# Recurrence biases placed in PSUM by ScalarE, tile transposes moved, GpSimd's increments removed

## The edit

The bias product leaves each step's bank. The biases are loaded as 128 equal rows, and ScalarE copies them into the bank (seed), for the first three banks at the start, and for step t + 3 in its list of step t: before the hh casts where step t has a tile, behind them where it has none. The matmuls then add to what stands in the bank; the first warm-up matmuls run on the three banks once. The products of step 0 now wait for two seeds. In steps with a coming tile, its transposes stand directly behind those of h on TensorE, its hs_hi cast behind the hh casts and the seed on ScalarE, and its hs_lo behind hl on VectorE. GpSimd no longer increments a semaphore of its own before each scatter, and waits for the rows and slots only at the first scatter of a group. Lines that only declare semaphores are left out.

```diff
@@ -116,9 +116,7 @@
         whr = sb("whr", [P, KC, HW])
         whr_hi = sb("whr_hi", [P, KC, HW], F32R)
         whr_lo = sb("whr_lo", [P, KC, HW], F32R)
-        bias2 = sb("bias2", [2, HW])
-        bias_hi = sb("bias_hi", [2, HW], F32R)
-        b_parts = sb("b_parts", [P, HW], F32R)
+        bias = sb("bias", [P, HW])
         two_ones = sb("two_ones", [P, P], F32R)
         we_hi = [sb(f"we_hi{k}", [P, E * D], F32R) for k in range(KC)]
         we_lo = [sb(f"we_lo{k}", [P, E * D], F32R) for k in range(KC)]
@@ -224,9 +221,8 @@
         whr_lo_ready = sem("whr_lo_ready")
         wx_hi_ready = sem("wx_hi_ready")
         wx_lo_ready = sem("wx_lo_ready")
-        b_hi_ready = sem("b_hi_ready")
-        b_lo_ready = sem("b_lo_ready")
-        b_ready = sem("b_ready")
+        bits_set = sem("bits_set")
+        seeded = sem("seeded")
         we_hi_ready = sem("we_hi_ready")
         we_ready = sem("we_ready")
         be_hi_ready = sem("be_hi_ready")
@@ -387,9 +383,10 @@
 
             def scatter_rows(r, t):
                 v, use, s = unit(t)
-                pool.wait_ge(slots_ready, r + 1)
-                pool.wait_ge(xn_in[v], (use + 1) * 16)
-                pool.sem_inc(pool_go, 1)
+                if t == members(r)[0]:
+
+                    pool.wait_ge(xn_in[v], (use + 1) * 16)
+                    pool.wait_ge(slots_ready, r + 1)
                 pool.indirect_dma_start(
                     out=srt[:, :], out_offset=bass.IndirectOffsetOnAxis(ap=slot[:, t:t + 1], axis=0),
                     in_=rows[v][:, s, :], in_offset=None).then_inc(scat[v], 16)
@@ -423,17 +419,21 @@
             first = xT[0, :, :].rearrange("p (k n) -> p k n", k=KC)
             act.dma_start(xg[0][:, :, 0:P], first[:, :, 0:P]).then_inc(x_first_in, 16)
             act.dma_start(whr[:, :, :].rearrange("p k n -> p (k n)"), WhR).then_inc(whr_in, 16)
-            act.dma_start(bias2[:, :], b2).then_inc(b_in, 16)
+            act.dma_start(bias[:, :], b2).then_inc(b_in, 16)
             act.wait_ge(warm_ready, 2)
             nc.scalar.activation(warm[:, 1:2], warm[:, 0:1], ACT.Tanh)
 
-
-            act.wait_ge(b_in, 16)
-            nc.scalar.copy(bias_hi[:, :], bias2[:, :]).then_inc(b_hi_ready, 1)
             act.wait_ge(wx_in, 16)
             nc.scalar.copy(wx_hi[:, :, :], wx[:, :, :]).then_inc(wx_hi_ready, 1)
-            act.wait_ge(b_lo_ready, 1)
-            nc.scalar.copy(b_parts[0:1, :], bias_hi[0:1, :].bitcast(F32)).then_inc(b_ready, 1)
+
+            def seed(t):
+
+                if t >= NA:
+
+                    act.wait_ge(h_ready, t - NA + 1)
+                    if t > NA:
+                        act.wait_ge(lg_ready, t - NA)
+                nc.scalar.copy(acc[t % NA][:, 0:HW], bias[:, :]).then_inc(seeded, 1)
 
             def x_high(u):
                 g, half = u // 2, u % 2
@@ -490,14 +490,25 @@
                 nc.scalar.copy(hs_hi[q % RP][:, :, :].rearrange("p k n -> p (k n)"),
                                turned[q][:, 0:D]).then_inc(t_hi, 1)
 
+            act.wait_ge(b_in, 16)
+            act.wait_ge(bits_set, NA)
+            for t in range(NA):
+                seed(t)
             x_high(1)
             for t in range(LAST):
                 if t < T:
                     tanh(t)
                 if 1 <= t <= T:
                     store_logits(t - 1)
+                if t in TILE_AT and t + NA <= T:
+                    seed(t + NA)
                 if t < T:
                     h_high(t)
+                if t not in TILE_AT and t + NA <= T:
+                    seed(t + NA)
+                q = TILE_AT.get(t + 1)
+                if q is not None:
+                    tile_high(q)
                 if t in X_HIGH:
                     x_high(X_HIGH[t])
                 if t - 1 in CHOOSE and t < T:
@@ -508,9 +519,6 @@
                     bias_high((t - 2) // 4)
                 if 4 <= t < 20 and t % 4 == 0:
                     bias_row((t - 4) // 4)
-                q = TILE_AT.get(t + 1)
-                if q is not None:
-                    tile_high(q)
                 if t == T:
                     exps(CHOOSE[T])
 
@@ -528,12 +536,9 @@
                 dve.wait_ge(v_chain, link(ins))
 
             V.memset(two_ones[:, :].bitcast(F32), 0.0).then_inc(zeros, 1)
-            V.memset(b_parts[:, :].bitcast(F32), 0.0).then_inc(zeros, 1)
-            dve.wait_ge(zeros, 2)
+            dve.wait_ge(zeros, 1)
             V.memset(two_ones[0:2, :].bitcast(F32), 1.0).then_inc(zeros, 1)
 
-            dve.wait_ge(b_hi_ready, 1)
-            V.tensor_tensor(b_parts[0:2, :], bias2[:, :], bias_hi[:, :].bitcast(F32), ALU.subtract).then_inc(b_lo_ready, 1)
             dve.wait_ge(whr_in, 16)
             V.tensor_copy(whr_hi[:, :, :], whr[:, :, :]).then_inc(whr_hi_ready, 1)
             dve.wait_ge(whr_hi_ready, 1)
@@ -698,6 +703,9 @@
             for t in range(LAST + 1):
                 if t < T:
                     h_low(t)
+                q = TILE_AT.get(t + 1)
+                if q is not None and t < T:
+                    tile_low(q)
                 if t in copy and t < T:
                     table_copy(copy[t])
                 if t in X_LOW:
@@ -726,7 +734,7 @@
                 if t == COPY[T] + 2:
                     table_skips()
                 q = TILE_AT.get(t + 1)
-                if q is not None:
+                if q is not None and t >= T:
                     tile_low(q)
                 q = TILE_AT.get(t)
                 if q is not None:
@@ -739,12 +747,7 @@
 
             def project_begin(t):
                 a, u, cols = acc[t % NA], t // 2, slice(t % 2 * P, (t % 2 + 1) * P)
-                if t >= NA:
-
-                    pe.wait_ge(h_ready, t - NA + 1)
-                    if t > NA:
-                        pe.wait_ge(lg_ready, t - NA)
-                mm(a[:, 0:HW], two_ones[:, :], b_parts[:, :], start=True)
+                pe.wait_ge(seeded, t + 1)
                 pe.wait_ge(xhi_ready, u)
                 mm(a[:, 0:D], x_hi[u % XP][:, 0, cols], wx_hi[:, 0, :])
                 mm(a[:, 0:D], x_hi[u % XP][:, 0, cols], wx_lo[:, 0, :])
@@ -764,8 +767,7 @@
                 n = slice(0, HW) if t < T else slice(D, HW)
                 a = acc[t % NA][:, n]
                 if t == T:
-                    pe.wait_ge(lg_ready, T - NA)
-                    mm(a, two_ones[:, :], b_parts[:, n], start=True)
+                    pe.wait_ge(seeded, T + 1)
                 for k in range(KC):
                     pe.wait_ge(hi_ready, KC * (t - 1) + k + 1)
                     mm(a, hh[:, k, :], whr_hi[:, k, n])
@@ -846,21 +848,23 @@
 
             pe.wait_ge(warm_ready, 1)
             for n in range(WARM):
-                mm(prk[:, :], idle[:, 0:P], idle[:, :], start=True, stop=True)
+                bank = acc[n] if n < NA else prk
+                last = mm(bank[:, :], idle[:, 0:P], idle[:, :], start=True, stop=True)
+                if n < NA:
+
+                    last.then_inc(bits_set, 1)
 
 
             pe.wait_ge(wx_in, 16)
             pe.wait_ge(x_first_in, 16)
+            pe.wait_ge(seeded, 2)
             for k in range(KC):
-                mm(acc[0][:, 0:D], xg[0][:, k, 0:P], wx[:, k, :], start=(k == 0))
+                mm(acc[0][:, 0:D], xg[0][:, k, 0:P], wx[:, k, :])
             pe.wait_ge(whr_in, 16)
             pe.wait_ge(h0_in, 16)
             for k in range(KC):
-                mm(acc[0][:, 0:D], h0[:, k, :], whr[:, k, 0:D])
-            pe.wait_ge(b_ready, 1)
-            pe.wait_ge(zeros, 3)
-            mm(acc[0][:, 0:D], two_ones[:, :], b_parts[:, 0:D], stop=True).then_inc(pre_ready, 1)
-            mm(acc[1][:, 0:HW], two_ones[:, :], b_parts[:, :], start=True)
+                last = mm(acc[0][:, 0:D], h0[:, k, :], whr[:, k, 0:D], stop=(k == KC - 1))
+            last.then_inc(pre_ready, 1)
             pe.wait_ge(xg_in[0], 16)
             for k in range(KC):
                 mm(acc[1][:, 0:D], xg[0][:, k, P:2 * P], wx[:, k, :])
@@ -873,6 +877,9 @@
             for t in range(LAST + 1):
                 if t < T:
                     turn_h(t)
+                coming = TILE_AT.get(t + 1)
+                if coming is not None:
+                    turn(coming)
                 if t + 2 < T:
                     project_end(t + 2)
                 busy = TILE_AT.get(t) is not None
@@ -884,11 +891,8 @@
                     overlaps()
                 if t < T:
                     recur_high(t + 1)
-                q = TILE_AT.get(t + 1)
-                if q is not None:
-                    turn(q)
-                if q is not None and q in FIRST:
-                    j = ROUND_OF[q]
+                if coming is not None and coming in FIRST:
+                    j = ROUND_OF[coming]
                     pe.wait_ge(tab_ready, j + 1)
                     upcoming = entries(pe, 1, j, 0, FIRST[j + 1] - FIRST[j], (E - 1) * D)
                 if t < T:
@@ -900,6 +904,7 @@
                 q = TILE_AT.get(t)
                 if q is not None:
```

(10 more changed lines are left out.)

## The computation

```python
xW = einsum('ntd,dh->nth', x, Wx) + b                  # N=128, T=64, D=H=256
h_t = tanh(h_{t-1} @ Wh + xW_t)                        # hs: (128, 64, 256)
logits = einsum('bsd,ed->bse', hs, router_w) + router_b # E=8
weights, top1 = max(softmax(logits)), argmax(softmax(logits))
y = (expert_w[top1] @ hs + expert_b[top1]) * weights
out = x + y
```

## Where the time went without the edit

| what | value |
|---|---|
| time, median of 3 runs | 239.91 us (239.8 to 240.91) |
| the profiled execution's own time | 240.08 us |
| its span in the trace | 237.9 us |
| mean granted TensorE clock | 0.963 |
| TensorE busy, of the span | 214.1 us (90%) |
| VectorE busy | 170.2 us (72%) |
| ScalarE busy | 107.9 us (45%) |
| GpSimd busy | 144.0 us (61%) |
| matmuls acc<-b_parts,two_ones of 264 columns | 63 |
| first product with h0 starts (the weights land) | 6.58 us |
| first tanh starts | 7.87 us |
| TensorE's busy time between 215 and 220 us, 220 and 238 us | 4.51 us, 2.42 us |

### Its profile

How to read it: one execution, slowest core, us unless ns; L and a number is a source line. 1 busy time by engine, 2 the same in 40 slices (tenths; PEclk the granted TensorE clock), 3 DMA queues, 4 the chain that set the end, 5 groups by cost and what they waited for, 6 DMA issues and landing times.

```text
span 237.9 us, 5968 instructions
## 1 busy us (share of the span) xinstructions
PE 214.1 (90%) x1748; PEld 200.4 (84%) x1748; DVE 170.2 (72%) x721; ACT 107.9 (45%) x396; POOL 144.0 (61%) x168
## 2 busy tenths in 40 slices
PE   7899999999999999999999999999997898999400
PEld 3789888798998999999999999999986788998300
DVE  1567777885886788778878887788799886887400
ACT  3577778655544536453645463544442133332000
POOL 8000543615747476767676767676767776777750
PEclk9999999999999999999999999999998599999955
DMA  6999998769989998998899879848967469997210
GB/s 205 417 372 384 389 387 276 236 211 259 412 277 324 353 309 292 306 405 287 279 331 390 249 261 292 335 165 264 369 193 290 153 221 388 323 309 219 82 49 0
DMA packets 31669, 66.98 MB, mean 282 GB/s; under 512 B 4241, under 2 KB 13077, under 8 KB 31510
## 3 DMA queue, kind: packets, MB, share of 16 engines
q1 hardware_dynamic: 22692, 40.52, 52.8%
q0 software_dynamic: 8528, 25.70, 27.7%
q10 hardware_dynamic: 420, 0.40, 0.6%
HBM read 38.75 MB, written 28.77 MB: 284 GB/s over the span
## 4 chain that ended last, share of the span: by engine, by line
PE 78%; DVE 5%; DMA 5%; issue 4%; POOL 2%; ACT 1%; ACTq 0%; DVEq 0%; POOLq 0%
PE acc L738 47%; PE py L738 17%; PE hTp L785 7%; PE tTp L825 4%; DMA out<-tile_out,tile_id 3%; POOL out L404 2%; DMA whr<-WhR 2%; PE prk L738 2%; DVE tile_out L690 1%; DVE hs_lo L678 1%; PE hTp L825 1%; DVE hl L554 1%; DVE scan L628 0%; ACT hh L460 0%; ACT hs_hi L490 0%
## 5 line engine op out<-in xcount | busy, mean ns | idle before, releaser
L393 POOL DMA_INDIRECT sorted_rows<-rows,slot x64 | 68.2, 1066 | 54.2 <-DVE slot L608 35.5
L404 POOL DMA_INDIRECT out<-tile_out,ring x55 | 54.5, 991 | 26.4 <-DVE tile_out L690 13.7
L554 DVE TENSOR_TENSOR hl<-hTp,hh 128x128 fp32r<-128x128 f32 x128 | 31.0, 284 | 16.5 <-ACT hh L460 16.1
L490 ACT CAST hs_hi<-tTp 128x256 fp32r<-128x256 f32 x52 | 19.4, 373 | 51.0 <-PE tTp L825 50.4
L460 ACT CAST hh<-hTp 128x128 fp32r<-128x128 f32 x128 | 27.8, 269 | 30.0 <-PE hTp L785 30.0
L738 PE MATMUL acc<-wx_lo,x_hi 128*128 128x256 f32 x124 | 40.0, 323 | 0.0
L738 PE MATMUL acc<-whr_hi,hh 128*128 128x264 f32 (+1 forms) x128 | 37.1, 310 | 0.5 <-ACT hh L460 0.5
L738 PE MATMUL acc<-whr_lo,hh 128*128 128x264 f32 (+1 forms) x128 | 33.9, 285 | 0.0
L690 DVE SCALAR_TENSOR_TENSOR tile_out<-py,ring 128x256 f32<-128x256 f32 x52 | 25.1, 483 | 11.6 <-PE py L738 10.4
L738 PE MATMUL acc<-wx_hi,x_hi 128*128 128x256 f32 x124 | 31.9, 280 | 0.0
L738 PE MATMUL acc<-whr_hi,hl 128*128 128x264 f32 (+1 forms) x128 | 29.6, 312 | 1.7 <-issue 1.2
(11 more groups left out here) (126 smaller groups left out, 503.5 us busy)
## 6 DMA issues: line engine op xcount, KB each, us to landing
ring<-sorted_rows SPq DMA_DIRECT2D x71, 264.0 KB, 4.7
rows<-x SPq DMA_DIRECT2D x16, 512.0 KB, 8.9
xg<-xT SPq DMA_DIRECT2D x15, 512.0 KB, 5.5
sorted_rows<-filler SPq DMA_DIRECT2D x8, 264.0 KB
ring<-weT SPq DMA_DIRECT2D x1, 2048.0 KB, 10.8
sorted_rows<-rows,slot POOLq DMA_INDIRECT x64, 5.7
out<-tile_out,ring POOLq DMA_INDIRECT x55, 4.4
xg<-xT SPq DMA_DIRECT2D x1, 384.0 KB, 5.4
```

Source lines behind the costliest of these rows:

```text
L393: pool.indirect_dma_start(out=srt[:, :], out_offset=bass.IndirectOffsetOnAxis(ap=slot[:, t:t + 1], axis=0), in_=rows[v][:, s, :], in_offse ...
L404: pool.indirect_dma_start(out=out_rows, out_offset=bass.IndirectOffsetOnAxis(ap=index, axis=0), in_=tile_out[q % RO][:, :], in_offset=None ...
L490: nc.scalar.copy(hs_hi[q % RP][:, :, :].rearrange("p k n -> p (k n)"), turned[q][:, 0:D]).then_inc(t_hi, 1)
L554: V.tensor_tensor(hl[:, k, :], hTp[k][:, 0:P], hh[:, k, :].bitcast(F32), ALU.subtract).then_inc(lo_ready, 1)
```

## On the chip

New time over old: 1.0079, so slower.

The change made the kernel slightly slower: 242.3 us (median of 10 runs) against 240.63 us (10 runs), a ratio of 1.0079 with a 95% interval of 1.0051 to 1.0108. All ratios here leave out executions that took over 1.5% more than the fastest of their kernel, which drops none of these ten, but four of the ten with the bias rows loaded first and one of the ten with the GpSimd part alone; every median is over all executions.

A forecast was written before the change was run, and what follows sets the result against it. TensorE was taken to pace the tile steps, recurrence latency the first 22 steps, and GpSimd's scatters the end. Terms -4.8 + 2.2 + 1 - 3 = -4.6 us gave 235.3 us, range 231 to 239.

The forecast's parts named there:

- the start: Kernel start: acc[0]'s first products wait for the bias load and two seeds, formerly under the weight load; about +1 us.
- GpSimd's increments: Last 22 scatters: if increments cost 0.1 to 0.2 of each 0.30 gap, removal saves 2 to 4 us; taken as 3.
- The missing bias product in tile steps: 40 tile steps before step 64, TensorE setting the pace: dropping a 0.12 us product from each saves about 4.8 us.
- ScalarE's seeds in early steps: Eight steps where two large casts fill ScalarE: each loses about 0.28 us to its seed, +2.2 us.
- The way to slower that the prediction called the strongest: Tile steps: seed ahead of hh casts delays 40 steps by 0.28 us, +11 us, about 246 us; any slowdown 0.07.

## Review

### Why the prediction was wrong

The prediction was 235.3 us, 4.6 us less than before; the kernel became 0.8% slower. Of the four terms of its sum two were right; the start, taken as 1 us, and GpSimd's increments, taken as 3 us, make up the miss.

- **The missing bias product in tile steps, -4.8 us: right.** TensorE issues without a gap there, a step fell from 2.83 to 2.71 us, and the steps from 22 to 63 from 119.0 to 114.6 us, 3.8 of these 4.4 us in the 37 steps that wait for no table. The moved transposes have no part in those: alone they left the 37 steps at 106.4 us, and gave a ratio of 1.0003.
- **ScalarE's seeds in early steps, +2.2 us: right.** It came from eight steps at 0.28 us, in which ScalarE is full; it was seven at about 0.31 (the eighth, step 16, was 2.97 us long before and 2.91 after), so that the two errors cancel. From the tanh of step 1 to that of step 15 the time rose from 30.40 to 32.57 us, and with the seeds begun only in step 22 it was 30.40 again.
- **The start, +1 us: mis-sized, and the main cause of the outcome.** The first tanh moved from 7.87 to 12.83 us, and that of step 1 from 10.79 to 16.02. The prediction named the mechanism (the first products wait for the bias load and two seeds), but no row stood behind its price: it did not say when a load grown from 2 rows to 128 would land. These rows (132 KB), issued at 2.14 us, landed at 8.21, after the recurrent weights at 6.27, and behind them stood eight products that were half hidden before. The sum had no term for TensorE's clock: the products took 634 ns each, where those of the recurrent weights took 379 before, since TensorE ended its warm-up at 4.5 us, before its clock had come up, and then waited 4.5 us. Keeping it busy until the bias landed gave 1.6 us back at the first tanh and 2.15 at the next. With the bias products of the first three banks put back and all else as in the change, the tanh of step 1 was at 10.81 us and the kernel took 236.7 us, a ratio of 0.987.
- **GpSimd's increments, -3 us: wrong.** The step that failed is "if the increments cost 0.1 to 0.2 of each gap of 0.30". The rows showed a gap, not what fills it: it is 0.30 us without the increments too, and the scatters follow every 1.29 us. The last 22 scatters run without a break in both kernels, so the end stands 21 x 1.29 = 27.1 us behind the last one that waited for its tile (202.32 us before, 205.50 after). With the GpSimd part alone the kernel took 239.0 us, a ratio of 0.9951 (0.9913 to 0.999), some 1.2 us less by another way, which stays open.

The way to slower that the prediction called the strongest, seeds that hold up the hh casts in each tile step (about 246 us), did not occur: such a step fell from 2.83 to 2.70 us. Its working is off as well: 249 us come out if the seeds' 11 us are added to the -4.8 (239.9 + 11 - 4.8 + 2.2 + 1), not put in their place as it says, which would give 254. With the start sized at 5.0 and the increments at 0, the sum of the prediction gives -4.8 + 2.2 + 5.0 = +2.4 us, and with the 1.2 us of the GpSimd part taken off +1.2; the measured +1.9 (0.79% of 240.6 us) lies between.

The slow products of the start fit what the Trainium skill says, page "TensorE: Matmul & The Clock Gate", section "What's actually happening": the array runs at half rate by default, and activity releases it. By that rule, the traces agree: a weight load of a product of step 0 takes 337 ns behind the idle time, 186 to 190 ns for the recurrent weights before, and 330 to 338 ns later where the granted clock is 0.50, which is 1.2 of 2.4 GHz.

### What to carry to other kernels

Work taken from a busy engine in the steady state has a price at the start, where data, not the engine, is waited for: look at what the first output of the kernel will now wait for, price the bytes at the landing times of that queue in that stretch, and look at what idle time does to the engine that waits. A method that pays in the steady state may begin some steps late; here the old way for the first steps and the new one behind gave a ratio of 0.982 where the whole change gave 1.008. And a constant gap between two instructions is not the price of what is written between them until a run without it shows another gap.

### What the runs showed of the hardware

- A load of 132 KB took 6.0 us when issued third in its queue beside the big loads of the start, and 3.7 us when issued first; then the 264 KB issued behind it took 6.9 us instead of 4.8.
- After seven warm-up matmuls (some 630 ns each) and some 4.5 us without one, fp32 products of 256 columns took 634 ns each, against 379 for those of the recurrent weights before. The granted clock reads 1.00 for both stretches. With the bias rows loaded first, products ran at the fast rate, then TensorE was idle for 2.06 us, and the next took 631 ns with the column at 0.50. So in the changed kernel's trace it is the duration of a matmul that tells the slow clock at the start, not this column.
- ScalarE's copy of 128x264 values into a PSUM bank cost 0.31 us of pitch, TensorE's bias product of the same size 0.12 to 0.13.
- An indirect DMA issue on GpSimd is followed by 0.30 us of idle time, with or without a wait and an increment in it: 1.29 us from one to the next.
